# Graph attention on one core: order and buffers of the last row tiles

**Profiler page.** One profiled execution on the slowest core, in us unless ns is written; L12 is line 12 of the kernel. 1 busy time (PEld: TensorE's weight loads), 2 busy tenths in 40 slices (PEclk: granted clock), 3 DMA queues, 4 the chain that ended last, 5 costly groups with the idle time before them and its releaser, 6 DMA issues. The chain is left out here.

```text
span 712.7 us, 12017 instructions
## 1 busy us (share of the span) xinstructions
PE 687.7 (96%) x3904; PEld 380.8 (53%) x3904; DVE 495.8 (70%) x1008; ACT 431.8 (61%) x665; POOL 149.4 (21%) x157
## 2 busy tenths in 40 slices
PE   5899989999999999999999999999999999999986
PEld 4675545555555555555555555555555555555543
DVE  7967555677776676677676766777667667777753
ACT  6766515756574667656665576657565775666582
POOL 1599980303002030302003030301103030200000
PEclk9999999999999999999999999999999999999999
DMA  9924964989999999999999999989999999997576
GB/s 317 357 94 98 210 173 129 207 222 206 233 221 221 208 226 218 211 220 220 220 234 235 202 213 226 229 206 219 225 210 229 221 214 219 224 201 150 125 173 137
DMA packets 298968, 147.92 MB, mean 208 GB/s; under 512 B 269504, under 2 KB 282560, under 8 KB 298944
## 3 DMA queue, kind: packets, MB, share of 16 engines
q1 hardware_dynamic: 298944, 147.62, 91.9%
HBM read 76.28 MB, written 4.19 MB: 113 GB/s over the span
## 5 line engine op out<-in xcount | busy, mean ns | idle before, releaser
L542 PE MATMUL ps_o<-v_hl,parts_t 128*128 128x512 f16 x1024 | 345.9, 380 | 5.5 <-DMA parts_t<-parts 5.5
L544 PE MATMUL ps_o<-v_hl,parts_t 128*128 128x256 f16 x1024 | 279.3, 273 | 0.0
L1012 DVE TENSOR_TENSOR parts<-prob,parts 128x1024 f16<-128x1024 f32 x128 | 163.5, 1278 | 136.0 <-ACT parts L785 136.0
L542 PEld LDWEIGHTS ps_o<-v_hl,parts_t 128*128 128x128 f16 x1024 | 100.0, 98 | 126.4 <-DMA parts_t<-parts 7.5
L775 ACT ACTIVATE prob<-prob,exp_bias,exp_scale 128x1024 f32<-128x1024 f32 x128 | 158.7, 1240 | 1.1
L785 ACT CAST parts<-prob 128x1024 f16<-128x1024 f32 x128 | 133.9, 1046 | 22.1 <-DMA parts_t<-parts 19.3
L819 ACT COPY ps_s<-ps_s 128x512 f32<-128x512 f32 x56 | 31.9, 570 | 184.5 <-DVE p_max L976 179.7
L976 DVE CUSTOM_DVE_ANT_0 prob<-ps_s,prob,p_max 128x512 f32<-128x512 f32 x154 | 114.9, 747 | 24.8 <-issue 18.5
L544 PEld LDWEIGHTS ps_o<-v_hl,parts_t 128*128 128x128 f16 x1024 | 100.1, 98 | 35.0
L377 POOL TENSOR_TENSOR gf<-gf 128x128 f32<-128x128 f32 x14 | 7.4, 530 | 446.0 <-ACT gf L793 446.0
L483 PE MATMUL ps_s<-ht_hi,ga 128*128 128x512 f16 x168 | 63.9, 380 | 4.0 <-DVE p_max L976 2.1
(11 more groups left out here) (126 smaller groups left out, 806.8 us busy)
## 6 DMA issues: line engine op xcount, KB each, us to landing
prob<-in_adj_dram SPq DMA_DIRECT2D x128, 512.0 KB, 4.6
x_out<-in_x_dram SPq DMA_DIRECT2D x32, 128.0 KB, 4.2
out_dram<-x_out SPq DMA_DIRECT2D x32, 128.0 KB, 4.2
prob<-in_x_dram SPq DMA_DIRECT2D x7, 512.0 KB, 8.0
parts_t<-parts SPq DMA_TRANSPOSE x128, 4.7
prob<-in_x_dram SPq DMA_DIRECT2D x2, 256.0 KB, 2.9
w_in<-in_L_gnn_W_Q_dram SPq DMA_DIRECT2D x1, 256.0 KB, 4.2
w_in<-in_L_gnn_W_K_dram SPq DMA_DIRECT2D x1, 256.0 KB, 4.5
```

The source lines that it names most:

```text
L542: nc.tensor.matmul(ps_o[:, j % 2, :], parts_t[:, q, 0, col, :], v_hl[:, m, :], start=(m == 0), stop=False)
L544: last = nc.tensor.matmul(ps_o[:, j % 2, 0:D], parts_t[:, q, 1, col, :], v_hl[:, m, 0:D], start=False, stop=(m == TILES - 1))
L1012: nc.vector.tensor_tensor(parts[:, q % 2, 1, :], prob[:, j % ABUFS, q * PAIR:(q + 1) * PAIR], parts[:, q % 2, 0, :], ALU.subtract).then_in ...
```

**Old kernel.**

| what | before |
|---|---|
| median of three runs | 715.94 us |
| the profiled execution | 714.43 us |
| its span | 712.7 us |
| TensorE (PE) busy | 687.7 us, 96% |
| VectorE (DVE) busy | 495.8 us, 70% |
| ScalarE (ACT) busy | 431.8 us, 61% |
| GpSimd (POOL) busy | 149.4 us, 21% |
| DMA queue q1, share of 16 engines | 91.9% |

**Computes.**

```python
def reference(x, adj, W_Q, W_K, W_V):          # x 4096 x 256, adj 4096 x 4096, W 256 x 256
    h = jnp.maximum(_layernorm(x, axis=-1), 0.0)
    HQ, HK = h @ W_Q, h @ W_K
    scores = (HQ @ HK.T) * adj / sqrt(256)
    return x + softmax(scores, axis=1) @ (h @ W_V)
```

**Patch.** The last turn of the last pair is written out on each engine in place of `body(LOOPS, 1, False)`. On TensorE three instead of four chunks of value products stand beside the seven products of a block, and `products_2_6` of the next block stands right behind `products_3_7`; on VectorE both additions come ahead of the scalings; on ScalarE `seed_d` comes ahead of the exponentials of the second pair. Parts of the last two tiles are written to the memory of `ht_hi` and `t_hi`, and turned into that of `ht_lo` and `t_lo`, four places for each tile; ScalarE casts the odd pairs, VectorE the even ones. The last tile's value products of the low values go to a bank of their own, `bank_a`, and the first half of its result waits for these only.

```diff
@@ -121,6 +121,10 @@
 
         t_hi = sb("t_hi", [P, PAIRS, DC, PAIR], F16)
         t_lo = sb("t_lo", [P, PAIRS, DC, PAIR], F16)
+
+        parts_own = (ht_hi.rearrange("p d n -> p (d n)").rearrange("p (q h m) -> p q h m", q=PAIRS, h=2), t_hi)
+        parts_t_own = (ht_lo.rearrange("p d n -> p (d n)").rearrange("p (q h b n) -> p q h b n", q=PAIRS, h=2, n=P),
+                       t_lo.rearrange("p q h (b n) -> p q h b n", n=P))
 
         x_rows = prob[:, 2:4, :].rearrange("p a (g b d) -> p (a g) b d", b=BPC, d=D)
 
...
@@ -220,7 +228,6 @@
                 body(i, 0, True)
                 body(i, 1, True)
             body(LOOPS, 0, True)
-            body(LOOPS, 1, False)
 
         def block_count(i, n, b):
 
@@ -300,10 +307,32 @@
                 tile(i, 2 + 2 * v, more)
                 tile(i, 3 + 2 * v, more)
 
+            def transpose_own(k, q):
+
+                sp.wait_ge(low_own, PAIRS * k + q + 1)
+                sp.dma_start_transpose(parts_t_own[k][:, q].rearrange("p h b n -> p (h b) n"),
+                                       parts_own[k][:, q].rearrange("p h m -> p (h m)")).then_inc(turned_own[k][q], 16)
+
             main_turns(sp, turn)
-            tile(LOOPS + 1, 2, False)
-            tile(LOOPS + 1, 3, False)
-            store_tile(LOOPS + 1, 3)
+            tile(LOOPS, 4, False)
+            for q in range(PAIRS):
+                transpose_pair(LOOPS, 5, q)
+                if q == 1:
+                    load_residual(LOOPS, 5)
+            transpose_own(0, 0)
+            transpose_own(0, 1)
+            store_tile(LOOPS, 4)
+            transpose_own(0, 2)
+            transpose_own(0, 3)
+            load_residual(LOOPS, 6)
+            transpose_own(1, 0)
+            store_tile(LOOPS, 5)
+            transpose_own(1, 1)
+            transpose_own(1, 2)
+            load_residual(LOOPS, 7)
+            transpose_own(1, 3)
+            store_tile(LOOPS, 6)
+            store_tile(LOOPS, 7)
             sp.wait_ge(stored, 16 * TILES)
 
         @block.gpsimd
@@ -669,12 +698,75 @@
                 product_4(i, v, 3)
                 weigh_values(i, j + 1, 5)
 
+            def weigh_own(q):
+
+                pe.wait_ge(turned_own[0][q], 16)
+                if q == 0:
+                    pe.wait_ge(out_ready, TILES - 3)
+                for b in range(BPP):
+                    m = q * BPP + b
+                    nc.tensor.matmul(ps_o[:, 0, :], parts_t_own[0][:, q, 0, b, :], v_hl[:, m, :],
+                                     start=(m == 0), stop=False)
+                    last = nc.tensor.matmul(ps_o[:, 0, 0:D], parts_t_own[0][:, q, 1, b, :], v_hl[:, m, 0:D],
+                                            start=False, stop=(m == TILES - 1))
+                last.then_inc(weighed, 1)
+
+            def weigh_last(q):
+
+                pe.wait_ge(turned_own[1][q], 16)
+                if q == 0:
+                    pe.wait_ge(c11_scaled, (TILES - FIRST) // 2 * PAIRS)
+                    pe.wait_ge(out_ready, TILES - 2)
+                for b in range(BPP):
+                    m = q * BPP + b
+                    last = nc.tensor.matmul(bank_a[:, 0:D], parts_t_own[1][:, q, 0, b, :], v_hl[:, m, D:2 * D],
+                                            start=(m == 0), stop=(m == TILES - 1))
+                if q == PAIRS - 1:
+                    last.then_inc(weighed_low, 1)
+                for b in range(BPP):
+                    m = q * BPP + b
+                    nc.tensor.matmul(ps_o[:, 1, 0:D], parts_t_own[1][:, q, 0, b, :], v_hl[:, m, 0:D],
+                                     start=(m == 0), stop=False)
+                    last = nc.tensor.matmul(ps_o[:, 1, 0:D], parts_t_own[1][:, q, 1, b, :], v_hl[:, m, 0:D],
+                                            start=False, stop=(m == TILES - 1))
+                last.then_inc(weighed, 1)
+
             main_turns(pe, turn)
-            for r in (6, 7):
-                weigh_values(LOOPS + 1, 1, r)
-            for j in (2, 3):
-                for r in range(CH):
-                    weigh_values(LOOPS + 1, j, r)
+            i, v, j = LOOPS, 1, 4
+            products_1_5(i, v, 1)
+            weigh_values(i, j - 1, 6)
+            products_3_7(i, v, 0)
+            products_2_6(i, v, 1)
+            weigh_values(i, j - 1, 7)
+            product_4(i, v, 0)
+            weigh_values(i, j, 0)
+
+            products_1_5(i, v, 2)
+            weigh_values(i, j, 1)
+            products_3_7(i, v, 1)
+            products_2_6(i, v, 2)
+            weigh_values(i, j, 2)
+            product_4(i, v, 1)
+            weigh_values(i, j, 3)
+
+            products_1_5(i, v, 3)
+            weigh_values(i, j, 4)
+            products_3_7(i, v, 2)
+            products_2_6(i, v, 3)
+            weigh_values(i, j, 5)
+            product_4(i, v, 2)
+            weigh_values(i, j, 6)
+            weigh_values(i, j, 7)
+
+            products_3_7(i, v, 3)
+            weigh_values(i, j + 1, 0)
+            product_4(i, v, 3)
+            for r in range(1, CH):
+                weigh_values(i, j + 1, r)
+            for q in range(PAIRS):
+                weigh_own(q)
+            for q in range(PAIRS):
+                weigh_last(q)
 
         @block.scalar
         def _(act):
@@ -892,14 +984,47 @@
                     seed_d(i, v + 1, 0)
                 high_parts(i, j + 2, 1)
 
+            def high_own_parts(k, q):
+
+                act.wait_ge(exp_done, PAIRS * (TILES - 2 + k) + q + 1)
+                nc.scalar.copy(parts_own[k][:, q, 0, :], prob[:, 2 + k, q * PAIR:(q + 1) * PAIR]
+                               ).then_inc(high_done, 1)
+
             main_turns(act, turn)
-            for q in (2, 3):
-                exp_pair(LOOPS + 1, 2, q)
-                high_parts(LOOPS + 1, 2, q)
-            bias_of(LOOPS + 1, 3)
-            for q in range(PAIRS):
-                exp_pair(LOOPS + 1, 3, q)
-                high_parts(LOOPS + 1, 3, q)
+            i, v, j = LOOPS, 1, 4
+            seed_b(i, v, 1)
+            keep_p5(i, v, 1)
+            exp_pair(i, j, 2)
+            high_parts(i, j, 2)
+            seed_d(i, v, 1)
+            exp_pair(i, j, 3)
+            high_parts(i, j, 3)
+
+            seed_b(i, v, 2)
+            keep_p5(i, v, 2)
+            bias_of(i, j + 1)
+            exp_pair(i, j + 1, 0)
+            high_parts(i, j + 1, 0)
+            seed_d(i, v, 2)
+            exp_pair(i, j + 1, 1)
+            high_parts(i, j + 1, 1)
+
+            seed_b(i, v, 3)
+            keep_p5(i, v, 3)
+            exp_pair(i, j + 1, 2)
+            high_parts(i, j + 1, 2)
+            seed_d(i, v, 3)
+            exp_pair(i, j + 1, 3)
+            high_parts(i, j + 1, 3)
+
+            for k in range(2):
+                bias_of(LOOPS + 1, 2 + k)
+                exp_pair(LOOPS + 1, 2 + k, 0)
+                exp_pair(LOOPS + 1, 2 + k, 1)
+                high_own_parts(k, 1)
+                exp_pair(LOOPS + 1, 2 + k, 2)
+                exp_pair(LOOPS + 1, 2 + k, 3)
+                high_own_parts(k, 3)
 
         @block.vector
         def _(dve):
@@ -984,23 +1109,36 @@
                 dve.wait_ge(c11_full, block_count(i, n, b + 1))
                 scale_block(i, n, b, 0, 0, 2 * b, bank_a, c11_scaled)
 
-            def finish_c12(i, n, b):
+            def add_c12(i, n, b):
                 dve.wait_ge(c12_full, block_count(i, n, b + 1))
                 dve.wait_ge(p5_kept, block_count(i, n, b + 1))
                 nc.vector.tensor_tensor(bank_b[b % 2], bank_b[b % 2], p5[:, b % 2, :], ALU.add
                                         ).then_inc(c12_added, 1)
+
+            def scale_c12(i, n, b):
                 dve.wait_ge(c11_scaled, block_count(i, n, b + 1))
                 dve.wait_ge(c12_added, block_count(i, n, b + 1))
                 scale_block(i, n, b, 0, 1, 2 * b + 1, bank_b[b % 2], c12_scaled)
 
-            def finish_c22(i, n, b):
+            def finish_c12(i, n, b):
+                add_c12(i, n, b)
+                scale_c12(i, n, b)
+
+            def add_c22(i, n, b):
                 dve.wait_ge(u3_full, block_count(i, n, b + 1))
+                dve.wait_ge(c12_added, block_count(i, n, b + 1))
                 nc.vector.tensor_tensor(p5[:, b % 2, :], bank_d, p5[:, b % 2, :], ALU.add).then_inc(c22_added, 1)
+
+            def scale_c22(i, n, b):
                 if b > 0:
 
                     dve.wait_ge(c21_scaled, block_count(i, n, b))
                 dve.wait_ge(c22_added, block_count(i, n, b + 1))
                 scale_block(i, n, b, 1, 1, 2 * b, p5[:, b % 2, :], c22_scaled)
+
+            def finish_c22(i, n, b):
+                add_c22(i, n, b)
+                scale_c22(i, n, b)
 
             def finish_c21(i, n, b):
                 dve.wait_ge(c22_scaled, block_count(i, n, b + 1))
@@ -1119,12 +1257,18 @@
                 nc.vector.tensor_tensor(o_scale[:, b:b + 1], p_inv[:, b:b + 1], v_scale[:],
                                         ALU.mult).then_inc(o_chain, 1)
```

(69 more changed lines are left out.)

**Predicted.** TensorE was taken to bound the kernel almost to the end, with 5.5 us of idle time removable at most. 5.5 - 1.5 + 0.5 = 4.5 us took 715.9 to 711.4 us, range 709.0 to 714.5 us.

**Outcome.** Run time stayed within half a per cent, down by 0.21%.

The changed kernel takes 714.14 us, the median of 22 runs (711.17 to 716.29 us); the kernel before, in runs beside it, 715.66 us. The ratio is 0.9979, with a 95% interval from 0.9969 to 0.9989: faster by 0.2%, 1.5 us. The forecast was 711.4 us, within 709.0 to 714.5 us; the time lies in the range, the gain is a third of the forecast one, which was 4.5 us. The profiled execution took 714.86 us with a span of 713.1 us, more than the median of the 22; so the two profiles are compared for where time goes, not for their totals.

What follows compares the result with a forecast made beforehand.

Steps and rivals of the forecast that it cites:

- about 1 us: Last turn on TensorE: about 1 us given back because products standing closer together meet their seeds from ScalarE and VectorE sooner.
- the last pair's products come earlier: Last pair's turn on TensorE: its products stand earlier, leaving more value products to cover the last transposes; no separate size.
- 5.5 us of idle time that can go: TensorE's last stretch, 675 to 709.43 us: idle time, nearly all value products waiting for turned parts; 5.5 us can go at most.
- a late first transpose: Start of the parts' own transposes: about 0.5 us given back for a first own transpose that lands late.
- the last result step: End of kernel: the first half of the last result no longer follows the last product; one step of 0.49 us leaves the path.
- the shared buffers were the limit: End of kernel: casts into two shared buffers wait for transposes, 7.1 us in all, causing TensorE's 5.5 us of waits.
- The strongest way to the other side: Last stretch: transposes are the limit and closer products stall four blocks about 1.5 us each; 718 us, held unlikely.

**Why the forecast gain was three times too large.**

**The main cause: a new circle of waits between ScalarE and VectorE held the closer products back.** The changed kernel gained 1.5 us (ratio 0.9979) instead of the forecast 4.5 us. The step that failed was a mis-sized term: "about 1 us" given back for products that now stand closer together and meet their seeds sooner (a seed is a partial sum that ScalarE copies to where TensorE adds the next products). No row stood behind this 1 us. Measured, the products' waits in the last turn rose from 0.3 to 5.6 us, as much as the removed waits for turned parts had been (5.5 us). Nor did the last pair's products come earlier, as the prediction said: the last one started at 678.04 us, and at 677.91 us before. The change had also put ScalarE's seed copy ahead of an exponential. VectorE works in program order, and its subtraction, which stands ahead of its next additions, waits for the cast behind that exponential: 3.07 us in each of two blocks, where the kernel before showed 1.65 us. The Trainium skill ("TensorE: Matmul & The Clock Gate", section "Architectural detail: the array is 16× 32×32, not 1× 128×128") says that "ACT/DVE are strict FIFO"; the traces agree, with those waits ahead of additions that did not need the cast. With only the exponential put back ahead of the seed copy, VectorE waited 1.65 us, a block took 8.22 instead of 9.64 us, the products' waits were 1.96 us, the last product started at 674.95 us, and the ratio to the kernel before was 0.9926 (0.9898 to 0.9954). That is a gain of 5.3 us, and 3.8 us more than the changed kernel's; by the ends of the two intervals these 3.8 us can be 1.1 to 6.5 us.

**The sum with measured terms.** The forecast was 5.5 us of idle time that can go, less 1 us for the closer products, less 0.5 us for a late first transpose, plus 0.5 us for the last result step. The products' waits rose by 5.6 - 0.3 = 5.3 us and no transpose landed late, so with what the profiles show it is 5.5 - 5.3 - 0 + 0.5 = 0.7 us, and the fall of the clock told below takes 1.5 us more in the profiled execution. The median gained 1.5 us. The profiles, one execution each, do not account for this difference. The 5.5 us were read a little too widely as well: 0.2 us of them stood at 649 us, ahead of the stretch at the end.

**That the shared buffers were the limit held for the order of before.** The chain of cast, subtraction and transpose through two buffers was named as the source of 5.5 us of TensorE's waits. With places of their own, VectorE's share of the casts and the split last result, but the order of before, the ratio was 0.9962 (0.9937 to 0.9988), so these three gain together; they were not run apart. With the closer order and the shared buffers it was 1.0004 (0.9980 to 1.0029), no gain, although TensorE's waits for turned parts were all but gone there too (0.24 us), with 4.8 us of waits of the products instead. So their absence in the changed kernel does not show by itself what the places are worth. That the closer order as written took back part of the places' gain is likely but not shown, since the intervals of 0.9962 and 0.9979 (0.9969 to 0.9989) overlap.

**The late first own transpose was over-sized for the change, and real without the closer order.** 0.5 us were set aside for a first own transpose that lands late. The changed kernel shows no such wait; with the order of before it was 2.2 us. More value products behind the last product do cover that transpose. With ScalarE's exponential put back the closer order had a span of 708.5 us against 710.0 us with the order of before, in one profiled execution each; the intervals of their ratios, 0.9926 and 0.9962, overlap, so what the closer order adds is not shown by the medians.

**The last result step was right.** The forecast took 0.5 us off the path, since the first half of the last result no longer follows the last product. From the end of the last matmul to the start of the last result step 0.60 us passed before and about 0.1 us after (710.37 to 710.46 us): 0.5 us, as forecast.

**The strongest way to the other side did not come about as a whole.** It wanted transposes as the limit and closer products stalling four blocks by 1.5 us each. The second half came, 5.6 us of stalls against 6 us named; the first did not, since in the changed kernel TensorE did not wait for a transpose once at the end. It was held unlikely on the ground that the DMA engines were 70% busy, which says nothing about the stalls; these should have been weighed by themselves.

**Not foreseen: the clock.** In the profiled execution of the changed kernel the granted clock fell from 2.4 to 1.2 GHz behind the wait of 2.97 us (0.50 from 679 to 681 us), and starts of matmuls of 512 columns stood 0.43 instead of 0.22 us apart until about 681.2 us. The Trainium skill ("TensorE: Matmul & The Clock Gate", section "HAM oscillation — how this bites in real kernels") tells of waits that throttle the engine, which then starts cold; this wait agrees, while one of 2.45 us in the kernel before had no fall behind it. With the wait filled by unused matmuls the clock stayed at 1.00 and the stretch to the last result step was 1.5 us shorter in the profile, while the median kept the ratio 0.9979 (0.9955 to 1.0002). In the 22 runs of the changed kernel time and clock go together: the four with a mean granted clock of 1.000 took 711.2 to 713.9 us, the seven with 0.995 or less 714.9 to 716.3 us. This mean covers the whole execution (in the profiled one it was 0.98 over the first 100 us as well), so how much of it is the fall at the end stays open.

**What to carry to other kernels.**

When products are moved closer on TensorE, go round the whole circle of the engines that feed them: what stands in program order between one engine's answer and the next engine's question counts, needed or not, and 1.4 us of an exponential at the wrong place was paid in each of the two blocks measured. Freeing a buffer and changing an order are two changes; each should be measured alone, since here all of them together gained 1.5 us, and 5.3 us once a single step of ScalarE's order was put back. A wait that is gone from the trace is not yet time won: TensorE's waits for turned parts all but vanished also in a kernel that gained nothing. A gain bounded by "all idle time behind point X" holds only if the work ahead of X keeps its pace.

**What the runs showed of the hardware.**

TensorE's granted clock fell behind waits of 2.97 us (changed kernel) and 2.23 us (places of their own with the order of before), but not behind one of 2.45 us in the kernel before, where the granted clock was 1.00 at every stretch from 600 to 705 us: the length of a single wait did not decide it in these traces. The same cast of 128 x 1024 values from float32 to float16 took 0.69 us on VectorE and 1.04 us on ScalarE. The eight transposes into places of their own took 3.9 to 5.9 us from issue to landing in the kernel with the order of before, no less than the 3.68 and 4.59 us in the chain of the kernel before; what the places saved was the casts' waiting for them (7.1 us from 640 us on before, 2.9 us there).
